# Grouped-query scores: query heads dealt to two channel blocks by group, scores in two 64-row halves of the array

**Profiler page.** One profiled execution on the slowest core, in us unless ns is written; L12 is line 12 of the kernel. 1 busy time (PEld: TensorE's weight loads), 2 busy tenths in 40 slices (PEclk: granted clock), 3 DMA queues, 4 the chain that ended last, 5 costly groups with the idle time before them and its releaser, 6 DMA issues.

```text
span 641.2 us, 7265 instructions
## 1 busy us (share of the span) xinstructions
PE 527.9 (82%) x2168; PEld 320.4 (50%) x2168; DVE 434.5 (68%) x814; ACT 229.9 (36%) x393; POOL 244.8 (38%) x256
## 2 busy tenths in 40 slices
PE   1798769899888799899878798899878797588983
PEld 0233124455465565455556564454555565357972
DVE  3446996843999937854999937854999916526741
ACT  2041015174323335274323343274323313255531
POOL 1133550432545510545554510545554510163442
PEclk9878899799999979799999998799999977698985
DMA  9301001010000001012000101012000001000000
GB/s 331 125 9 42 0 4 66 2 29 20 1 1 1 32 22 34 0 35 81 1 1 2 33 22 33 0 41 74 1 0 1 0 16 34 0 33 1 2 1 33
DMA packets 9745, 18.63 MB, mean 29 GB/s; under 512 B 1712, under 2 KB 6128, under 8 KB 9712
## 3 DMA queue, kind: packets, MB, share of 16 engines
q1 hardware_dynamic: 8624, 14.85, 7.1%
q10 hardware_dynamic: 1088, 3.41, 1.4%
HBM read 13.01 MB, written 2.10 MB: 24 GB/s over the span
## 4 chain that ended last, share of the span: by engine, by line
PE 41%; DVE 33%; issue 15%; ACT 5%; POOL 3%; DMA 1%; DVEq 1%; SPq 0%; POOLq 0%; ACTq 0%
PE bank L898 16%; PE bank L908 9%; DVE aS L679 6%; DVE xm L699 5%; DVE aS L677 5%; DVE Sr L688 5%; DVE nmx L704 4%; PE bank L1105 2%; PE bank L987 2%; ACT qd L577 2%; POOL xm L353 2%; PE bank L919 2%; PE bank L891 2%; DMA rowt<-rows 1%; PE bank L946 1%
## 5 line engine op out<-in xcount | busy, mean ns | idle before, releaser
L347 POOL TENSOR_TENSOR pr<-Sr,rT 128x512 f32<-128x512 f32 x64 | 81.2, 1268 | 134.9 <-DVE Sr L688 134.9
L987 PEld LDWEIGHTS bank<-Vd,xm 128*128 128x128 f32 x512 | 66.8, 201 | 69.7 <-issue 66.2
L454 ACT ACTIVATE xm<-xm 128x512 f32<-128x512 f32 x64 | 40.3, 630 | 158.3 <-POOL xm L353 158.3
L987 PE MATMUL bank<-Vd,xm 128*128 128x18 f32 x512 | 68.5, 268 | 33.2 <-DVE On L713 32.3
L688 DVE TENSOR_TENSOR_SCAN Sr<-wS,aS 128x512 f32<-128x512 f32 x64 | 87.8, 1371 | 5.7 <-DVE aS L679 0.8
L946 PE MATMUL bank<-pr,Ct 128*128 128x512 f32 x128 | 71.7, 644 | 9.8 <-POOL pr L347 9.8
L353 POOL TENSOR_TENSOR xm<-xm,nmx 128x512 f32<-128x512 f32 x64 | 66.6, 1041 | 27.7 <-DVE nmx L704 26.0
L966 PE MATMUL bank<-kd,qd 128*128 128x256 f32 x256 | 68.8, 392 | 4.9 <-ACT qd L577 4.3
L898 PE MATMUL bank<-xm,Wt 128*128 128x512 f32 (+1 forms) x144 | 67.8, 612 | 2.4 <-DVE tj L666 2.4
L329 POOL TENSOR_TENSOR xm<-tj,xs 128x512 f32<-128x512 f32 x24 | 27.7, 1177 | 110.1 <-DVE tj L666 89.3
L966 PEld LDWEIGHTS bank<-kd,qd 128*128 128x128 f32 x256 | 47.4, 192 | 16.6 <-ACT qd L577 8.2
(11 more groups left out here) (125 smaller groups left out, 774.7 us busy)
## 6 DMA issues: line engine op xcount, KB each, us to landing
xt<-x SPq DMA_DIRECT2D x5, 512.0 KB, 3.4
ct<-ctxT SPq DMA_DIRECT2D x4, 512.0 KB, 3.3
hid<-x SPq DMA_DIRECT2D x4, 512.0 KB, 3.5
Wt<-wpack ACTq DMA_DIRECT2D x1, 1856.0 KB, 12.5
out<-x SPq DMA_DIRECT2D x3, 512.0 KB, 2.7
Wt<-wpack ACTq DMA_DIRECT2D x1, 1024.0 KB, 7.4
mt<-mask SPq DMA_DIRECT2D x8, 128.0 KB, 2.7
xn<-sx SPq DMA_DIRECT2D x16, 64.0 KB, 2.3
```

The lines of the kernel that those rows point to most:

```text
L347: eng.tensor_tensor(pr[:, t % 2, :, :], Sr[:, t % 3, :, :], rT[:, t // 8, :, :], MUL).then_inc(q_pr, 1)
L987: m = mm(bank[OB][:, 18 * i:18 * i + 18], PTs[:, t % 2, 2 * i:2 * i + 2, :].rearrange("p k s -> p (k s)"), Vd[:, bb, 2 * h + i % 2, :, :]. ...
```

**Timings so far.**

| what | value |
|---|---|
| time, median of 3 runs | 645.25 us (644.68 to 645.9) |
| span of the profiled execution | 641.2 us |
| TensorE matmul (PE) busy | 527.9 us, 82% |
| VectorE (DVE) busy | 434.5 us, 68% |
| GpSimd (POOL) busy | 244.8 us, 38% |
| ScalarE (ACT) busy | 229.9 us, 36% |
| chain that ended last | PE 41%, DVE 33%, issue 15%, ACT 5%, POOL 3% |

**Task.**

```python
q = hidden_state @ Wq + bq            # 32 query heads of 8 channels
k = encoder_hidden_state @ Wk + bk    # 8 key heads of 8 channels
v = encoder_hidden_state @ Wv + bv
q = q.reshape(b, l, KVH, GROUPS, HD).transpose(0, 2, 3, 1, 4)   # KVH 8, GROUPS 4, HD 8
k = k.reshape(b, s, KVH, HD).transpose(0, 2, 1, 3)
v = v.reshape(b, s, KVH, HD).transpose(0, 2, 1, 3)
scores = jnp.einsum('bkgld,bksd->bkgls', q, k) * scale
scores = scores + encoder_attention_mask[:, :, None, :, :]
attn = jax.nn.softmax(scores, axis=-1)
out = jnp.einsum('bkgls,bksd->bkgld', attn, v)
out = out.transpose(0, 3, 1, 2, 4).reshape(b, l, H)
out = out @ Wo + bo
x = out + hidden_state                # then a layer norm
```

**Change tried.** The channels of the queries are reordered on the host so that block h holds query groups 2h and 2h + 1 of all eight key heads (16 rows for each key head). The keys, repeated twice instead of four times, then need one block of 128 rows, which is used with both query blocks: `keys` is called once instead of twice, the four key copies made by VectorE go, the four by ScalarE stay, and the query copies go from eight to four. Step t now takes sequence t // 2 and the key heads of row half t % 2. `scores` is called every second step and issues both halves' products, each over 64 rows: rows 0 to 63 to one bank, rows 64 to 127 to the other. It waits until the masks of both tiles before have been added. The weights get 128 columns narrower.

```diff
...
-           ("Wfr", E), ("Wfv", E), ("Q", E), ("K", E), ("V", KVH * S), ("O", E)]
+           ("Wfr", E), ("Wfv", E), ("Q", E), ("K", P), ("V", KVH * S), ("O", E)]
...
-M_G, M_K, NMASK = 0, 4, 8
-NCONSTS, NSET = 7, 8
+M_G, M_K, NMASK = 0, 2, 6
+GH = GR // 2
+NCONSTS, NSET = 7, 7
...
-        qd = sb("qd", [P, 2, GB, GR, L])
-        kd = sb("kd", [P, 2, GB, 4, L])
+        qd = sb("qd", [P, 2, GB, GH, L])
+        kd = sb("kd", [P, GB, 4, L])
...
-            (2, 3), (0, 1), (0, 1), 2, (3, 0), (1, 2), (3, 0), (1, 2), (3, 0), (1, 2))
+            2, (0, 1), (0, 1), 2, (3, 0), (1, 2), (3, 0), (1, 2), (3, 0), (1, 2))
...
                     act.wait_ge(p_s, c * NST)
-                    act.wait_ge(p_K, c * 2 + 2)
+                    act.wait_ge(p_K, c + 1)
                     for i in range(4):
-                        eng.activation(kd[:, 1, :, i, :], b(KEY[1], "time"), ACT.Identity, bias=kbi[:, 1, i:i + 1],
+                        eng.activation(kd[:, :, i, :], b(KEY, "time"), ACT.Identity, bias=kbi[:, i:i + 1],
                                        scale=mk[:, M_K + i:M_K + i + 1]).then_inc(a_kd, 1)
...
                         act.wait_ge(p_q, c * 2 + h + 1)
-                        for i in range(GR):
+                        for i in range(GH):
                             eng.activation(qd[:, h, :, i, :], b(QB[h], "time"), ACT.Identity, bias=qbi[:, h, i:i + 1],
...
-                    dve.wait_ge(p_s, c * NST)
-                    dve.wait_ge(p_K, c * 2 + 1)
-                    for i in range(4):
-                        eng.tensor_scalar(kd[:, 0, :, i, :], b(KEY[0], "time"), mk[:, M_K + i:M_K + i + 1], kbi[:, 0, i:i + 1],
-                                          MUL, ADD).then_inc(d_kd, 1)
...
                     pe.wait_ge(p_rd, g * NST + t + 1)
                     pe.nop().then_inc(p_o, 1)
 
-            def scores(g, t, r):
-                bb, h = divmod(t, 2)
-                if t == 0:
+            def scores(g, bb, r):
+
+                if bb == 0:
                     if r is not None:
                         pe.wait_ge(d_uv, r * 2 + 2)
                         pe.wait_ge(d_g2, r * 2 + 2)
-                    pe.wait_ge(a_qd, g * 8 + 4)
-                    pe.wait_ge(d_kd, g * 4 + 4)
+                    pe.wait_ge(a_qd, g * 4 + 4)
                     pe.wait_ge(a_kd, g * 4 + 4)
-                if t == 1:
-                    pe.wait_ge(a_qd, g * 8 + 8)
-                if t >= 2:
-                    pe.wait_ge(d_ms, g * NST + t - 1)
-                for i in range(2):
-                    m = mm(bank[SCB[t % 2]][:, 256 * i:256 * i + 256], qd[:, h, bb, 2 * i:2 * i + 2, :].rearrange("p g l -> p (g l)"),
-                           kd[:, h, bb, :, :].rearrange("p k s -> p (k s)"), start=True, stop=True)
-                m.then_inc(p_s, 1)
+                else:
+                    pe.wait_ge(d_ms, g * NST + 2 * bb)
+                for c in range(2):
+                    for n in range(2):
+                        at = slice(n * L, n * L + L)
+                        m = mm(bank[SCB[n]][:, 256 * c:256 * c + 256], qd[at, c, bb, :, :].rearrange("p g l -> p (g l)"),
+                               kd[at, bb, :, :].rearrange("p k s -> p (k s)"), start=True, stop=True)
+                        if c == 1:
+                            m.then_inc(p_s, 1)
 
             def turn_probs(g, t):
                 pe.wait_ge(a_ex, g * NST + t + 1)
...
                 pe.wait_ge(d_a, g * NST)
                 turn(g, xn, XA, p_xT[0], a_xn[0])
 
-            def keys(g, h, a):
+            def keys(g, a):
 
                 pe.wait_ge(ld_c, g * 16 + 16)
                 if a is None:
                     pe.wait_ge(ld_w2, 16)
                 else:
                     pe.wait_ge(d_ms, (a + 1) * NST)
-                channels(b(KEY[h], "time"), lambda kh: W("K", kh, h * P, P), lambda kh: ct[:, kh, :, :], p_K)
+                channels(b(KEY, "time"), lambda kh: W("K", kh), lambda kh: ct[:, kh, :, :], p_K)
 
             def part_one(a, c, f):
 
...
                     if t < NST:
                         if r is not None:
                             spread(r, t)
-                        if a is not None:
-                            scores(a, t, r)
+                        if a is not None and t % 2 == 0:
+                            scores(a, t // 2, r)
                     elif r is not None:
                         if t == NST:
                             turn_input(r + 1)
-                        else:
-                            keys(r, t - NST - 1, a)
+                        elif t == NST + 1:
+                            keys(r, a)
                     if a is not None and 2 <= t < NST + 2:
                         turn_probs(a, t - 2)
                     if r is not None and 2 <= t < NST + 2:
...
-        m[:, M_G + i] = (p // S) % GR == i
-        m[:, M_K + i] = p // (GR * S) == i
+        m[:, M_K + i] = (p // (GH * S)) % 4 == i
+    for i in range(GH):
+        m[:, M_G + i] = (p // S) % GH == i
...
-
-    wk1 = np.broadcast_to(l1["Wk"].reshape(E, KVH, 1, S), (E, KVH, GR, S)).reshape(E, E)
-    bk1 = np.broadcast_to(l1["bk"].reshape(KVH, 1, S), (KVH, GR, S)).reshape(E)
+    wq1 = l1["Wq"].reshape(E, KVH, 2, GH, S).transpose(0, 2, 1, 3, 4).reshape(E, E)
+    bq1 = l1["bq"].reshape(KVH, 2, GH, S).transpose(1, 0, 2, 3).reshape(E)
+    wk1 = np.broadcast_to(l1["Wk"].reshape(E, KVH, 1, S), (E, KVH, GH, S)).reshape(E, P)
+    bk1 = np.concatenate([np.broadcast_to(l1["bk"].reshape(KVH, 1, S), (KVH, GH, S)).reshape(P)] * 2)
-         "Wo": l0["Wo"].T, "Wfk": l0["Wfk"].T, "Wfr": l0["Wfr"].T, "Wfv": l0["Wfv"].T, "Q": l1["Wq"], "K": wk1,
+         "Wo": l0["Wo"].T, "Wfk": l0["Wfk"].T, "Wfr": l0["Wfr"].T, "Wfv": l0["Wfv"].T, "Q": wq1, "K": wk1,
-         "fk": l0["ffn_maa_k"], "fr": l0["ffn_maa_r"], "bq": l1["bq"], "bk": bk1}
+         "fk": l0["ffn_maa_k"], "fr": l0["ffn_maa_r"], "bq": bq1, "bk": bk1}
...
```

More of the change, by code:

```diff
@@ L74, in xattn_kernel @@
         rowt = sb("rowt", [P, NROW])
-        qsc = sb("qsc", [P, GR])
-        qbi = sb("qbi", [P, 2, GR])
-        kbi = sb("kbi", [P, 2, 4])
+        qsc = sb("qsc", [P, GH])
+        qbi = sb("qbi", [P, 2, GH])
+        kbi = sb("kbi", [P, 4])
         onef = sb("onef", [NPART * PQ, 2, P])
@@ L205, in xattn_kernel @@
         (p_var, d_vs, d_vi, a_sd, p_rg, a_rg, p_sp, d_t1, d_t2, d_og, p_wo, d_x1, d_mixc, p_fk, a_rk, a_kk, p_fr, a_tr, p_fv, d_y1,
-         d_hid, q_hb, p_hT, a_hT, ld_h, p_q, a_qd, p_K, d_kd, a_kd, p_V, d_V) = map(sem, (
+         d_hid, q_hb, p_hT, a_hT, ld_h, p_q, a_qd, p_K, a_kd, p_V, d_V) = map(sem, (
              "p_var d_vs d_vi a_sd p_rg a_rg p_sp d_t1 d_t2 d_og p_wo d_x1 d_mixc p_fk a_rk a_kk p_fr a_tr p_fv d_y1 "
-             "d_hid q_hb p_hT a_hT ld_h p_q a_qd p_K d_kd a_kd p_V d_V").split())
+             "d_hid q_hb p_hT a_hT ld_h p_q a_qd p_K a_kd p_V d_V").split())
         (p_s, d_ms, d_mx, q_dx, a_ex, p_pt, a_pt, p_av, d_ri2, d_on, p_ot, a_ot, p_w1, d_x3, q_fg, q_fb) = map(sem, (
@@ L267, in _ @@
             load_s(1)
-            sp.wait_ge(p_K, 2)
+            sp.wait_ge(p_K, 1)
             sp.wait_ge(p_V, 1)
@@ L284, in _ @@
                 store(g - 2)
-                sp.wait_ge(p_K, g * 2)
+                sp.wait_ge(p_K, g)
                 sp.wait_ge(p_V, g)
@@ L855, in _ @@
             dve.wait_ge(d_const, NCONSTS)
-            eng.tensor_scalar(qsc[:, :], mk[:, M_G:M_G + 4], float(S) ** -0.5, None, MUL).then_inc(d_set, 1)
+            eng.tensor_scalar(qsc[:, :], mk[:, M_G:M_G + GH], float(S) ** -0.5, None, MUL).then_inc(d_set, 1)
             dve.wait_ge(d_set, 1)
@@ L859, in _ @@
                 eng.tensor_scalar(qbi[:, h, :], qsc[:, :], vec("bq", h), None, MUL).then_inc(d_set, 1)
-                eng.tensor_scalar(kbi[:, h, :], mk[:, M_K:M_K + 4], vec("bk", h), None, MUL).then_inc(d_set, 1)
+            eng.tensor_scalar(kbi[:, :], mk[:, M_K:M_K + 4], vec("bk", 0), None, MUL).then_inc(d_set, 1)
             eng.tensor_scalar(gnh[:, :, :], vt[:, :, VI["gn_w"]:VI["gn_w"] + 2], 0.5, None, MUL).then_inc(d_set, 1)
@@ L1074, in part_one @@
                     if c is not None:
-                        pe.wait_ge(d_kd, c * 4 + 4)
                         pe.wait_ge(a_kd, c * 4 + 4)
```

**Outcome.** The kernel now needs 0.78% more time.

The changed kernel took 649.28 us (median of 7 runs, 648.03 to 650.64) where the kernel before took 644.8 us beside it (641.27 to 646.23). The ratio is 1.0078, with a 95% interval of 1.0051 to 1.0106: slower by about 0.8%. The profiled execution's span went from 641.2 us to 647.9 us, and the mean granted TensorE clock from 0.919 to 0.862.

The account below looks back on a forecast made before the run. VectorE was taken to bound the mixed stages, TensorE the last group. Savings of 4.5 us (key product), 1.5 (key copies), 2.3 (query copies), 3 (paired scores) and 1 (second stage), together 12 us, gave 633 us, range 627 to 640.

Parts of the forecast that it names:

- the first of the sum: End of mixed stages: one key product of 1.81 us goes, counted as about 1.1 us at four stage ends, 4.5 us.
- the key copies: Last group: VectorE's copies of the keys stand in the chain for 1.52 us; their removal was counted as 1.5 us saved.
- the query copies in the last group: Last group's chain: eight query copies taking 5.47 us become four, counted as 2.3 us saved.
- the second stage: Second stage: less work covers the key copies there, so another 1 us may be saved.
- The mixed stages: Recurrence beside attention: VectorE sets the pace, cheaper scores gain nothing, and its next recurrence step covers the wait for both masks.
- The last attention stage: Last group, attention alone: TensorE sets the pace; half of 0.44 us saved per step, some 3 us over 14 steps.
- The fallback price: Last group: if the 64-row halves run one after another, pairing costs about 2 us instead of giving 3; kernel 638 us.
- The way to a slower kernel: Mixed stages: idling TensorE gets half clock in a sixth of 48 steps, eight losing 2 us each; 649 us; slower 0.06.

**Why the prediction was wrong.**

**The main cause.** One key product of 128 rows was taken out of the place where a stage with recurrence ends and a stretch with the projections begins. There TensorE has only small values products left (probabilities times values), with waits for VectorE's averages between them, and its granted clock fell to half (1.2 in place of 2.4 GHz) for about 14 us (386.6 to 400.2 us in one stretch) where it had fallen for 3.2 us before. The four stretches with the projections, in which the change removes work, went from 291.1 us to 301.5 us. With the removed product put back over all rows, its result unread, they took 288.6 us and the kernel 644.5 us (1.0016 of before, 0.9979 to 1.0053); with the same product over 32 rows, equally long, they took 309.0 us and the kernel 665.6 us. So the removed work, by the rows it used and not by the time it filled, had held the clock there.

**The step that failed** is the first of the sum: the key product that goes, 1.81 us long, was counted as 1.1 us saved at each of four stage ends, 4.5 us in all. Beside it the sum had 1.5 us for the key copies and 2.3 us for the query copies in the last group and 1 us in the second stage, so that the four projection stretches should have become 9.3 us shorter. They became 10.4 us longer. The durations were taken at the clock of the kernel before, as if the clock did not depend on the work that was being taken away. Of the 4.8 us counted for the copies there was something: with the key product put back, the stretches are 2.5 us shorter than before (291.1 to 288.6). In the last group's chain of waits the query copies went from 5.47 to 1.46 us, more than the 2.3 us counted.

**The mixed stages**, in which one group's recurrence runs beside another's attention, were said to gain nothing from a cheaper score product, and to lose nothing by the wait for two masks, which VectorE's recurrence would cover. The first held, the second did not quite. They went from 64.8 to 65.8 us each, 2.9 us in all. Scores paired in the kernel before, its products unchanged, cost 9.3 us in these stages, so the pairing costs there; in the changed kernel VectorE waited for TensorE twice in each mixed stage, 1.31 and 0.89 us in the second of them, at pairs that met half clock, and in the same stage of the kernel before not at all. Steps behind these waits were shorter, so that 1.0 us of the 2.2 us remained in a stage.

**The last attention stage**, counted at 3 us less, gave more: 35.7 to 30.4 us. The two 64-row halves do run at once (eight instructions of a pair in 2.08 us where four of one half, issued alone, took 2.07 us, both at half clock). A step became only 0.12 us shorter (2.19 to 2.07 us), less than the 0.22 us counted, and the first five masks come 1.1 us closer together. Half of the gain was not in the sum at all: the scores of the last tile had stood behind the half projection of the output (1.99 us), so that its mask came 4.44 us after the one before it; as the second of a pair they now stand ahead of it, and it comes 1.78 us after, 2.7 us sooner.

**The fallback price**, 638 us if the halves ran one after another, was far off: with one 64-row tile issued per step the kernel took 713.5 us. The last attention stage took 65.0 us in place of 30.4 us, its clock at 0.53 with TensorE busy 62.9 us, and the mixed stages took 30.2 us more, their clock at 0.75.

**The way to a slower kernel** was that TensorE, idling more, would have half its clock in a sixth of the mixed stages' steps, which would lose 16 us and give 649 us. That the kernel took 649.3 us is luck. Half clock did decide, but at another place and for another reason. The mixed stages had a mean clock of 0.87, which is half clock for about a quarter of their time, and lost 2.9 us and not 16, because VectorE's own steps cover most of it. The projection stretches, where TensorE sets the pace, lost 10.4 us. Half clock had been given too small a chance.

Of the Trainium skill's page "TensorE: Matmul & The Clock Gate", the section "What's actually happening" says that the chip sets TensorE's clock "based on how busy the PE has been recently". The runs agree that the clock depends on the work just done, but busy time alone does not decide it here: 62.9 of 65 us busy with half the rows gave 0.53. The measurement decides.

Open is why the last attention stage takes 35.0 us at clock 0.80 with the removed key product put back (over all rows or over 32) and 30.4 us at 0.94 without, with the same code in it, and likewise 1.2 us more in each mixed stage. The traces of the changed kernel with and without the product over all rows show where, but not why. In the last attention stage the clock fell in the middle, from 598.3 to 608.5 us, though TensorE had been busy 1.91 of the 2 us before; without that product it did not fall there. At the end of a mixed stage it stayed at half for 10 us (362.8 to 373.0 us), and VectorE waited 1.37 us for the values; without that product it came back after 3.4 us, and VectorE did not wait. The rows at work are the same with and without, so they do not account for this. The two places took back 8.1 of the 12.9 us that putting the product back gained in the projection stretches.

**What to carry to other kernels.**

Before taking a TensorE product away, look at the granted clock in the windows around it: where the products beside it are small and full of waits, a large product that fills the array may be what keeps the stretch behind it at full clock, and its removal can cost more than its duration. Price a product over fewer rows by the clock as well as by its duration: here 64-row products paid in the last stage (35.7 to 30.4 us) when both halves ran at once, and took 65.0 us one half at a time. A pair of tiles that takes both banks at once gives up working on one while the other is read, and its price is read from the engine that waits behind it when the clock is at half, not at full. After such an edit look at the clock in the stages that were not edited, too: here they moved by several microseconds.

**What the runs showed of the hardware.**

How long TensorE was busy did not decide its granted clock alone; the rows at work counted too. Score products of 64 rows, one half at a time, with TensorE busy 62.9 of 65 us, ran at a mean clock of 0.53, close to the lower of its two levels (1.2 of 2.4 GHz); products of the same columns and order over 128 rows ran at 0.95, and pairs of 64-row halves at once at 0.94 (at 0.80, with the same code in that stage, in the two kernels with the key product put back over all rows or over 32). A product of 1.98 us over 32 rows was followed by about 14 us at half clock (394.3 to 408.0 us); the same product over 128 rows made the stretches behind such places 20.3 us shorter in all. A fall stood behind idle time as well: in the kernel before the clock fell at 387.1 us, behind 2 us in which TensorE was busy for 0.64 us.

Two 64-row products to two banks overlapped fully: eight instructions took 2.08 us where the four of one half took 2.07 us at the same clock. The page "TensorEngine Tiling (Array Packing)" of the Trainium skill states in "Key Properties" that different tiles can load weights and multiply in parallel; by these two rows the trace agrees.
